# A fused Mamba, attention and mixture-of-experts kernel: one scan instruction per step, and five small operations handed to GpSimd

## The chip, the cores and the metric

The kernel runs on one core of one Trainium2 chip. The metric is the device time of one execution in microseconds (us). The engines that compute are TensorE (PE in the profile, PEld for its weight loads), VectorE (DVE), ScalarE (ACT) and GpSimd (POOL). SyncE (SP) issues the DMAs. Every engine works through its own list of instructions in order, and waits on semaphores where it needs what another engine makes.

## The reference

The input x has the shape (32, 128, 64, 22): 32 samples, 128 channels, and 64 sequences of 22 places. Each sample goes through three layers: a two-directional Mamba block with a layer norm and a residual sum, an additive attention over 1408 tokens, and a mixture of eight experts of which each token uses two. Cut to what the change touches:

```
def step(h, inp):                      # the Mamba recurrence, 22 places, state 16
    dt_l, B_l, C_l, u_l = inp
    dA = exp(dt_l[:, :, None] * A)
    h = dA * h + (dt_l * u_l)[:, :, None] * B_l[:, None, :]
    y = einsum('bds,bs->bd', h, C_l)
...
y = (y - mu) / sqrt(var + 1e-05) * ln_w + ln_b       # norm of the Mamba block, then added to x
...
router_probs = softmax(x @ router_w + router_b)
top_p, top_i = top_k(router_probs, 2)
top_p = top_p / sum(top_p)
```

## The kernel before

**Steps.** The recurrence is cut into units and steps. A unit is one chunk of 22 or 21 sequences (484 or 462 columns) in one direction; a sample has six. A unit has 16 steps, one for each group of 16 of the 256 inner channels. In a step the 128 partitions hold 16 channels times 8 of the 16 states, so the step has two halves, j = 0 and j = 1. There are 32 x 6 x 16 = 3,072 steps. Step K works like this:

- DMAs bring dt and dt*u of the step into `RR` (a ring of four steps).
- ScalarE makes dA for each half, `exp` (L893), from `RR` into a PSUM bank of its own: bank 2*(K%2)+j. It first waits until step K-2 has been contracted.
- GpSimd makes dt*u*B for both halves in one instruction, `dbu` (L836), into `DBU`. It waits for the scan of step K-2.
- VectorE scans each half in place, `scan` (L1222), and multiplies both by C into `HC`, `con` (L1232).
- TensorE sums four steps of `HC` over the states into bank 4, `add` (L1037).

The first column of every sequence is marked so that its dA is zero: the scan starts afresh there and runs over all sequences of a half in one go.

**The rest.** The other stages are laid between the steps. After a chunk of Mamba output comes a tail: `oc` copies it to `OB`, `st1` takes mean and variance on VectorE (helper `stats`, L1205 to L1211), `rs1` makes the inverse root on GpSimd (L874, with `ALU.pow`), `ow` multiplies by the norm's weight on GpSimd (L795), `xt` on TensorE transposes the input block `XB` into a PSUM bank and adds the norm's bias with a second matmul for each of the 3 or 4 blocks of 128 tokens (L1118, L1119), and `yn` on VectorE (L1294) puts it together in `T12`. Then `st2`, `rs2` and `xh` (GpSimd, L804) make the attention's input. There are three tails a sample, 96 in all, with 352 blocks. The attention's tanh on ScalarE is `th` (L951, tile `THS`), its sum over heads on TensorE `score` (L1085). The expert stage has `ms` and `rs3` (statistics again), `x3n` (GpSimd, L813), `lgv` (logits plus bias, their maximum, and the difference, VectorE, L1320 to L1324), `lexp` on ScalarE, `rank` on GpSimd, `gates` (VectorE, L1341 to L1346), and for each block `gx` (GpSimd, L844, tile `PR`) and `out` (TensorE).

**The order.** A planner, `arrange`, sets each engine's list before anything runs. It plays the jobs through with a written cost and a due time for each (`add(key, engine, us, due, ...)`); a free engine takes the ready job that is due first. DMA jobs have a written cost too: that of `XB`, job `xb`, is 1.0 us plus a lag of 2.0 us. On the chip the lists then run in that order, whatever the real durations are. Four samples form one pass of the outer loop, eight passes in all.

Of the kernel before, what the change touches and what calls it, by code (L numbers as in the profile page):

```python
# [13 lines left out]
P = 128  # L14
# [10 lines left out]
def hybrid_kernel(nc, x, in_wT, conv_wT, conv_b, xproj_w, xprojT, dt_wT, dt_b, Alog, Dp, out_w, fuseT,  # L25
# [32 lines left out]
    with ctx:  # L58
# [3 lines left out]
        def sem(name):  # L62
# [13 lines left out]
        lnb_ = sb("lnb", [ROW1 + 1, P])  # L76
# [32 lines left out]
        DBU = sb("DBU", [P, 2, NSH, CW])  # L109
# [27 lines left out]
        cb, ones, lnb = w_dt[ROW1:ROW1 + 1, :, :], CP[ROW1:ROW1 + 1, :], lnb_[ROW1:ROW1 + 1, :]  # L137
# [16 lines left out]
        DA_BANK, Y_BANK = 0, 4  # L154
# [10 lines left out]
        per_sample = ("v_link s_x s_xb gn_stats gn_avg gn_ev gn_var gn_rstd xn_ready x_ps x_th xc_ready z_ps z_th z_ready "  # L165
# [3 lines left out]
                      "oo_done t2_done var_x rstd_x x3_ready x3t_ps x3t_ev lg_ps lg_ev lg_ready pexp pg_ready "  # L169
                      "pt_ps pt_ev st_g ld_g gx_done out_ps out_ev s_out").split()  # L170
        sm = {name: sem(name) for name in per_sample}
        (v_link, s_x, s_xb, gn_stats, gn_avg, gn_ev, gn_var, gn_rstd, xn_ready, x_ps, x_th, xc_ready, z_ps, z_th, z_ready,
# [3 lines left out]
         oo_done, t2_done, var_x, rstd_x, x3_ready, x3t_ps, x3t_ev, lg_ps, lg_ev, lg_ready, pexp, pg_ready,  # L176
# [14 lines left out]

        def place(g):
            h, r = divmod(g, HALF)
            t, par = divmod(TURN[r], 2)
            return h, t, par
# [9 lines left out]
            (lnb[:, :], ln_b.unsqueeze(0)),  # L205
# [196 lines left out]
        def body(n, S, prev, first=False):  # L402
# [88 lines left out]
            def plan():  # L491
# [5 lines left out]
                if cur:  # L497
                    for K in range(STEPS):
# [5 lines left out]
                        add(("dbu", K), "pool", 2.15, K - 0.5, K >= 2 and ("scan", K - 2, 1) or None, K and ("dbu", K - 1) or None,  # L504
                            fresh and ("load", K, 1) or None, u and g == 0 and ("bl", u) or None)
                        for j in range(NSH):
                            add(("scan", K, j), "dve", 1.07, K + 0.3 * j, ("exp", K, j), ("dbu", K),
                                ("scan", K, 0) if j else K and ("scan", K - 1, 1) or None)
                        add(("con", K), "dve", 1.07, K + 0.8, ("scan", K, 1), u and g == 0 and ("cl", u) or None, K and ("con", K - 1) or None,
# [62 lines left out]
                for i, b in enumerate(tails):  # L572
# [10 lines left out]
                    add(("xt", i), "pe", 0.55 * nt, at + 2.5, ("rs1", i), ("xb", i), i and ("gr", i - 1) or None,  # L583
# [55 lines left out]
                for m, b in enumerate(moes):  # L639
# [9 lines left out]
                    add(("lexp", m), "act", 0.2, at + 3.5, ("lgv", m))  # L649
                    add(("ge", m), "dve", 0.1 * nt + 0.3, at + 3.1, ("lgv", m))  # L650
                    add(("rank", m), "pool", 0.5 * nt + 0.2, at + 3.3, ("ge", m))
                    add(("gates", m), "dve", 1.1, at + 4, ("lexp", m), ("rank", m))
                    add(("pt", m), "pe", 0.1 * nt, at + 4.5, ("gates", m), frees=("ptc", m))
# [35 lines left out]
            with nc.Block() as block:  # L689
# [88 lines left out]
                def _(pool):  # L778
# [8 lines left out]
                    for key in order["pool"]:  # L787
                        what = key[0]
                        if what == "ow":
# [3 lines left out]
                            if i >= 1:  # L793
                                pool.wait_ge(gr_ps, i)
                            pool.tensor_tensor(YN[:, 0:L].rearrange("p (t n) -> p t n", n=P), OB[:, 0:L].rearrange("p (t n) -> p t n", n=P),  # L795
                                               lnw[:, :].unsqueeze(1).broadcast_to([P, L // P, P]), ALU.mult).then_inc(ow_ready, 1)
                        if what == "xh":
# [8 lines left out]
                        if what == "x3n":  # L806
# [5 lines left out]
                            for k in range(len(BLOCKS[moes[m]])):  # L812
                                pool.tensor_scalar(X3[:, k * P:(k + 1) * P], T12[:, a + k * P:a + (k + 1) * P], mv[:, 2, k, 0:1],  # L813
                                                   rs[:, 2, k:k + 1], ALU.subtract, ALU.mult).then_inc(x3_ready, 1)
                        if what == "rank":
# [10 lines left out]
                        if what == "dbu":  # L826
# [7 lines left out]
                            if K >= 2:  # L834
                                pool.wait_ge(scan_done, NSH * (K - 1))
                            pool.tensor_tensor(DBU[:, K % 2, :, 0:w],  # L836
# [32 lines left out]
                        if what in ("rs1", "rs2", "rs3"):  # L869
# [3 lines left out]
                            pool.wait_ge((var_y, var_t, var_x)[j], i + 1)  # L873
# [7 lines left out]
                def _(act):  # L881
                    for key in order["act"]:
                        what = key[0]
                        if what == "exp":
# [8 lines left out]
                            act.activation(ps[:, DA_BANK + K % 2 * NSH + j, 0:w], RR[:, K // 2 % 2, 0, g % 2, 0:w], ACT.Exp,  # L893
# [112 lines left out]
                def _(pe):  # L1006
# [12 lines left out]
                    for key in order["pe"]:  # L1019
# [93 lines left out]
                        if what == "xt":  # L1113
                            i = key[1]
                            A = claim(key)
                            pe.wait_ge(s_xb, 16 * (i + 1))
                            for k in range(len(BLOCKS[tails[i]])):
                                pe.matmul(ps[:, A, k * P:(k + 1) * P], XB[:, k * P:(k + 1) * P], ident[:, :], start=True, stop=False)  # L1118
# [316 lines left out]
```

## Time and profile before

| what | value |
|---|---|
| median of 3 runs | 13712.06 us (13710.61 to 13730.85) |
| the profiled execution | 13734.97 us |
| its span | 13733.2 us |
| DVE busy | 11840.1 us (86%) |
| ACT busy | 11438.7 us (83%) |
| PE busy | 10715.1 us (78%) |
| POOL busy | 9731.9 us (71%) |
| mean DMA rate | 155 GB/s |

The profiled execution lies 0.17% above the median. No engine is busy all the time; the busiest, VectorE, has 1,893 us in which it waits. The profile gives for each group of instructions the busy time, the mean duration of one, and which instruction ended the idle time before it. A wait ends with the releaser that came last. The view of busy time by stretch gives for each stretch its limits and length in us, then the busy us (and the number of instructions) of PE, PEld, DVE, ACT and POOL, the granted TensorE clock, the DMA share and GB/s. The timeline gives start and length in us, engine, line, operation, tiles, shapes and count, and in brackets the idle time before it with what ended it.

### The profile page before, as it was taken

How to read it: one execution, taken by the hardware profiler on the slowest of the kernel's cores; microseconds unless marked ns; L12 is line 12 of the kernel's file. 1: busy time of each engine (PE TensorE's matmuls, PEld its weight loads, DVE VectorE, ACT ScalarE, POOL GpSimd, SP SyncE). 2: the span in 40 equal slices, each digit the busy share in tenths (PEclk: the TensorE clock that was granted, in tenths of full speed). 3: DMA queues.
4: the chain of work that ended last, by engine and by line, in shares of the span. 5: the costliest groups of instructions: out<-in, count | busy, mean ns of one | idle time of the engine just before them, and what ended most of it. 6: DMA issues, size and time to landing. Idle time of an engine off the chain costs nothing. (4 is left out here: it accounts for less than half of the span.)

```text
span 13733.2 us, 195878 instructions
## 1 busy us (share of the span) xinstructions
PE 10715.1 (78%) x60204; PEld 4759.1 (35%) x60204; DVE 11840.1 (86%) x15542; ACT 11438.7 (83%) x21393; POOL 9731.9 (71%) x6199
## 2 busy tenths in 40 slices
PE   4777777787777777878777887788777887778776
PEld 1333333333333333333333333333333333333333
DVE  7898888888889888898888988889888888898883
ACT  4888888888888888888888888888888888888886
POOL 5777777776777777777677777677777777777773
PEclk7888888888888888888888888888888888888887
DMA  4555555555555545555455555555555555555552
GB/s 137 158 159 163 160 157 157 164 154 156 157 156 165 158 154 157 155 163 161 150 160 157 158 162 153 156 157 160 160 156 156 159 162 151 160 155 160 160 155 73
DMA packets 1470403, 2133.17 MB, mean 155 GB/s; under 512 B 85555, under 2 KB 1447916, under 8 KB 1469294
## 3 DMA queue, kind: packets, MB, share of 16 engines
q1 hardware_dynamic: 1469294, 2120.00, 51.3%
q8 instruction: 499, 8.18, 0.3%
q14 instruction: 610, 5.00, 0.1%
HBM read 1898.05 MB, written 221.65 MB: 154 GB/s over the span
## 5 line engine op out<-in xcount | busy, mean ns | idle before, releaser
L836 POOL TENSOR_TENSOR DBU<-RR,BR 128x924 f32<-128x924 f32 (+1 forms) x3072 | 6700.5, 2187 | 2987.8 <-DVE ps L1222 2219.4
L1222 DVE TENSOR_TENSOR_SCAN ps<-ps,DBU 128x484 f32<-128x484 f32 (+1 forms) x6144 | 6709.9, 1128 | 920.2 <-ACT ps L893 501.3
L951 ACT ACTIVATE THS<-GR,FC 128x512 f32<-128x512 f32 (+6 forms) x10752 | 5764.4, 598 | 214.9 <-PE ps L1085 198.1
L893 ACT ACTIVATE ps<-RR,aneg 128x484 f32<-128x484 f32 (+1 forms) x6144 | 3804.7, 642 | 925.0 <-DVE HC L1232 782.9
L1085 PE MATMUL ps<-THS,w2b 128*32 128x512 f32 (+8 forms) x21504 | 2624.2, 561 | 1249.2 <-ACT THS L951 1098.8
L1232 DVE TENSOR_TENSOR HC<-ps,CR 128x924 f32<-128x924 f32 (+1 forms) x3072 | 3479.3, 1134 | 102.7 <-PE ps L1037 17.9
L1037 PE MATMUL ps<-HC,sel 128*32 128x484 f32 (+1 forms) x12288 | 1708.5, 678 | 377.3 <-DVE HC L1232 376.9
L1085 PEld LDWEIGHTS ps<-THS,w2b 128*32 128x32 f32 x21504 | 561.4, 116 | 2596.4 <-ACT THS L951 1669.3
L1049 PE MATMUL ps<-XP,w_conv 128*128 128x462 f32 (+1 forms) x3088 | 1405.2, 599 | 60.7 <-PEq L1377 30.6
L844 POOL TENSOR_TENSOR PR<-PR,X3T 128x1024 f32<-128x1024 f32 x352 | 832.5, 2365 | 196.3 <-DMA PR<-hand_g 194.4
L1037 PEld LDWEIGHTS ps<-HC,sel 128*32 128x32 f32 x12288 | 421.8, 125 | 1547.7 <-issue 951.4
L1049 PEld LDWEIGHTS ps<-XP,w_conv 128*128 128x128 f32 x3088 | 582.8, 198 | 865.1 <-issue 722.5
L1177 PE MATMUL ps<-PR,ew 128*128 128x128 f32 x5632 | 821.1, 309 | 0.0
L1177 PEld LDWEIGHTS ps<-PR,ew 128*128 128x128 f32 x5632 | 796.7, 226 | 0.0
L1099 PE MATMUL ps<-XH,EX 128*128 128x129 f32 x4224 | 653.7, 313 | 28.7 <-DVE XC L1253 14.6
L1099 PEld LDWEIGHTS ps<-XH,EX 128*128 128x128 f32 x4224 | 588.2, 220 | 168.8 <-issue 84.5
L910 ACT ACTIVATE TH<-ps 128x462 f32<-128x462 f32 (+1 forms) x772 | 421.0, 545 | 269.7 <-PE ps L1056 122.4
L1031 PE MATMUL ps<-XC,diag 128*128 128x462 f32 (+1 forms) x768 | 548.5, 806 | 4.0 <-DVE G L1244 4.0
L959 ACT ACTIVATE EX<-ps,b2c 128x512 f32<-128x512 f32 (+3 forms) x672 | 392.6, 584 | 160.5 <-PE ps L1085 159.8
L1064 PE MATMUL ps<-XC,w_cp 128*40 128x462 f32 (+1 forms) x772 | 428.6, 687 | 122.7 <-DVE XC L1253 99.2
L1056 PE MATMUL ps<-XP,w_z 128*128 128x462 f32 (+1 forms) x772 | 450.3, 684 | 94.5 <-DVE T L1294 34.7
L850 POOL TENSOR_TENSOR DT<-DT,SP 128x462 f32<-128x462 f32 (+1 forms) x386 | 447.9, 1182 | 42.2 <-ACT SP L940 40.4
(130 smaller groups left out, 10319.3 us busy)
## 6 DMA issues: line engine op xcount, KB each, us to landing
RR<-hand SPq DMA_DIRECT2D x4096, 231.0 KB
RR<-hand SPq DMA_DIRECT2D x2056, 242.0 KB
PR<-hand_g SPq DMA_DIRECT2D x352, 512.0 KB, 6.6
BR<-hand_bc SPq DMA_DIRECT2D x256, 231.0 KB
CR<-hand_bc SPq DMA_DIRECT2D x256, 231.0 KB
hand<-DT SPq DMA_DIRECT2D x128, 462.0 KB, 5.1
hand<-SP SPq DMA_DIRECT2D x128, 462.0 KB, 5.9
BR<-hand_bc SPq DMA_DIRECT2D x130, 242.0 KB
```

Of the source, the lines that this page charges most:

```text
L836: pool.tensor_tensor(DBU[:, K % 2, :, 0:w], RR[:, K // 2 % 2, 1, g % 2, 0:w].unsqueeze(1).broadcast_to([P, NSH, w]), BR[:, u % 2, :, 0:w], ...
L844: pool.tensor_tensor(PR[:, :, :], PR[:, :, :], X3T[:, k * P:(k + 1) * P].unsqueeze(1).broadcast_to([P, EXPERTS, P]), ALU.mult).then_inc(gx ...
L893: act.activation(ps[:, DA_BANK + K % 2 * NSH + j, 0:w], RR[:, K // 2 % 2, 0, g % 2, 0:w], ACT.Exp, scale=aneg[:, d, HALF * hb + 2 * t + pa ...
L951: act.activation(THS[:, t % RING, 0:width(p, q)], GR[:, start_of(p, q):edges(p)[1]], ACT.Tanh, bias=FC[:, 16 * kt + 4 * q + r:16 * kt + 4 ...
L1031: pe.matmul(ps[:, Y_BANK, 0:w], diag[:, d, h, :], XC[:, u % 2, h, 0:w], start=True, stop=False, skip_group_check=True)
L1037: last = pe.matmul(ps[32 * t:32 * t + 32, Y_BANK, 0:w], sel[:, par, :], HC[:, (QUAD * b + i) % NHC, j, 0:w], start=False, stop=(QUAD * r + ...
L1049: pe.matmul(o, w_conv[:, d, t, h * P:(h + 1) * P], taken(d, c, t), start=(t == 0), stop=False)
L1085: pe.matmul(ps[32 * q:32 * q + 32, S, at:at + L], w2b[:, r, :], THS[:, (t + q) % RING, 0:L], start=(r == 0), stop=(r == 3), skip_group_che ...
L1099: last = pe.matmul(ps[:, A, 0:P + 1], EX[:, at:at + P], XH[:, kt, :], start=(kt == 0), stop=(kt == it))
L1177: pe.matmul(o, ew[:, e, :], PR[:, e, :], start=False, stop=False)
L1222: dve.tensor_tensor_scan(a, a, DBU[:, K % 2, j, 0:w], 0.0, ALU.mult, ALU.add).then_inc(scan_done, 1)
L1232: dve.tensor_tensor(HC[:, K % NHC, :, 0:w], ps[:, DA_BANK + K % 2 * NSH:DA_BANK + K % 2 * NSH + NSH, 0:w], CR[:, u % 2, :, 0:w], ALU.mult) ...
```

## The change

1. **One scan.** The two halves' dA lie side by side in PSUM (`DA`, columns 0 to w and w to 2w of two neighbouring banks), `DBU` is flat as well, and one scan instruction goes over 924 or 968 columns. It waits for both `exp` of its step. The planner has one job `scan` of 2.0 us where it had two of 1.07 us.
2. **The variances' constant.** `stats` on VectorE ends with the means and variances. The sum with 1e-5 is made by GpSimd ahead of its `ALU.pow`, with a wait between the two.
3. **The logits' maximum** is still found by VectorE, but the difference is made by GpSimd (`lsub`).
4. **The gates' normalisation**: VectorE makes the reciprocal of the sum, GpSimd multiplies (`lmul`).
5. **The norm's bias** is added to `XB` by GpSimd (`xbl`) before the transpose, and `xt` loses its second matmul of each block.

```
-    dve.wait_ge(da_ready, NSH * K + j + 1)
-    a = ps[:, DA_BANK + K % 2 * NSH + j, 0:w]
-    dve.tensor_tensor_scan(a, a, DBU[:, K % 2, j, 0:w], 0.0, ALU.mult, ALU.add).then_inc(scan_done, 1)
+    dve.wait_ge(da_ready, NSH * (K + 1))
+    a = DA[:, K % 2, 0:NSH * w]
+    dve.tensor_tensor_scan(a, a, DBU[:, K % 2, 0:NSH * w], 0.0, ALU.mult, ALU.add).then_inc(scan_done, 1)
...
-    act.activation(ps[:, DA_BANK + K % 2 * NSH + j, 0:w], RR[:, K // 2 % 2, 0, g % 2, 0:w], ACT.Exp,
+    act.activation(DA[:, K % 2, w * j:w * (j + 1)], RR[:, K // 2 % 2, 0, g % 2, 0:w], ACT.Exp,
...
-    for j in range(NSH):
-        add(("scan", K, j), "dve", 1.07, K + 0.3 * j, ("exp", K, j), ("dbu", K), ...)
+    add(("scan", K), "dve", 2.0, K, ("exp", K, 1), ("dbu", K), K and ("scan", K - 1) or None)
...
-    dve.tensor_scalar(va[:, j, 0:nt], mv[:, j, 0:nt, 1], 1e-5, None, ALU.add).then_inc(done, 1)
+    then(pool.tensor_scalar(va[:, j, 0:nt], mv[:, j, 0:nt, 1], 1e-5, None, ALU.add))
...
+if what == "lsub":
+    pool.wait_ge(max_done, m + 1)
+    pool.tensor_tensor(LP[:, 0:nt, :], LG[:, 0:nt, :], MX[...] broadcast, ALU.subtract).then_inc(lg_ready, 1)
+if what == "lmul":
+    pool.wait_ge(inv_done, m + 1)
+    pool.tensor_tensor(LP[:, 0:nt, :], LP[:, 0:nt, :], MX[...] broadcast, ALU.mult).then_inc(pg_ready, 1)
+if what == "xbl":
+    pool.wait_ge(s_xb, 16 * (i + 1))
+    pool.tensor_scalar(XB[:, 0:L], XB[:, 0:L], lnb[:, 0:1], None, ALU.add).then_inc(xb_ready, 1)
...
+    add(("xbl", i), "pool", 0.35 * nt, at - 2, ("xb", i))
-    add(("xt", i), "pe", 0.55 * nt, at + 2.5, ("rs1", i), ("xb", i), ...)
+    add(("xt", i), "pe", 0.28 * nt, at + 2.5, ("rs1", i), ("xbl", i), ...)
...
-    pe.matmul(ps[:, A, k * P:(k + 1) * P], XB[:, k * P:(k + 1) * P], ident[:, :], start=True, stop=False)
-    last = pe.matmul(ps[:, A, k * P:(k + 1) * P], ones[:, 0:P], lnb[:, :], start=False, stop=True)
+    last = pe.matmul(ps[:, A, k * P:(k + 1) * P], XB[:, k * P:(k + 1) * P], ident[:, :], start=True, stop=True)
```

The planner's costs have changed, so the lists are laid anew. Two places follow.

VectorE's list at the start of a pass of the outer loop, before: the scans (L1222) come in pairs where no other job is laid between the halves, and `stats` ends with L1211.

```order
L1232 TENSOR_TENSOR HC<-ps,CR 128x968
L1222 SCALAR_TENSOR_TENSOR ps<-ps,DBU 128x484
L1205 BN_STATS st<-OB 128x6 x4
L1209 BN_AGGR mv<-st 128x2 x4
L1211 TENSOR_SCALAR va<-mv 128x4
L1222 SCALAR_TENSOR_TENSOR ps<-ps,DBU 128x484
L1232 TENSOR_TENSOR HC<-ps,CR 128x968
L1222 SCALAR_TENSOR_TENSOR ps<-ps,DBU 128x484 x2
```

The same place of the changed kernel, where L1241 is the scan, L1227 and L1231 the statistics and L1251 the contraction:

```order
L1251 TENSOR_TENSOR HC<-ps,CR 128x968
L1241 SCALAR_TENSOR_TENSOR ps<-ps,DBU 128x968
L1227 BN_STATS st<-OB 128x6 x4
L1231 BN_AGGR mv<-st 128x2 x4
L1251 TENSOR_TENSOR HC<-ps,CR 128x968
L1241 SCALAR_TENSOR_TENSOR ps<-ps,DBU 128x968
```

One scan stands where two stood; the statistics, which stood between the two halves of a step, now stand between the scan and the contraction of one, and the sum with the constant is gone.

GpSimd's list at the start of the same pass, before. `YN` is `ow`, `rs` the inverse root, `XH` is `xh`, `EX` the attention's mask.

```order
L836 TENSOR_TENSOR DBU<-RR,BR 128x968 x3
L795 TENSOR_TENSOR YN<-OB,lnw 128x512
L874 TENSOR_TENSOR rs<-va,mhalf 128x4
L836 TENSOR_TENSOR DBU<-RR,BR 128x968 x3
L874 TENSOR_TENSOR rs<-va,mhalf 128x4
L804 TENSOR_SCALAR XH<-T,mv,rs 128x128 x4
L868 TENSOR_TENSOR EX<-EX,above 128x128
L836 TENSOR_TENSOR DBU<-RR,BR 128x968 x2
```

The same place of the changed kernel (L858 is `dbu`, L806 `xbl`, L896 the sum with the constant, L897 the inverse root):

```order
L858 TENSOR_TENSOR DBU<-RR,BR 128x968 x3
L806 TENSOR_SCALAR XB<-XB,lnb 128x512
L800 TENSOR_TENSOR YN<-OB,lnw 128x512
L858 TENSOR_TENSOR DBU<-RR,BR 128x968
L896 TENSOR_SCALAR va<-mv 128x4
L897 TENSOR_TENSOR rs<-va,mhalf 128x4
L858 TENSOR_TENSOR DBU<-RR,BR 128x968 x2
L806 TENSOR_SCALAR XB<-XB,lnb 128x384
L896 TENSOR_SCALAR va<-mv 128x4
L897 TENSOR_TENSOR rs<-va,mhalf 128x4
L814 TENSOR_SCALAR XH<-T,mv,rs 128x128 x4
L858 TENSOR_TENSOR DBU<-RR,BR 128x968 x2
```

Besides the sums with the constant, two `xbl` have come in. The second, of 384 columns, belongs to the tail after this one: its DMA may only start when TensorE has read `XB` for this tail, and it stands ahead of this tail's second statistics, of `xh` and of the next two `dbu`.

## Rows read from the trace of the kernel before

**Rows 1.** The page, part 1: busy time of each engine, share, instructions.

```profile
PE 10715.1 (78%) x60204; PEld 4759.1 (35%) x60204; DVE 11840.1 (86%) x15542; ACT 11438.7 (83%) x21393; POOL 9731.9 (71%) x6199
```

**Rows 2.** Busy time by stretch: two of one sample's six units, and the sum of six.

```profile
4318.30:4385.90 67.60, 49.34 (x252) 15.65 (x251) 61.04 (x67) 62.18 (x106) 47.33 (x32) 0.80 0.50 152
4385.90:4449.60 63.70, 51.10 (x290) 21.73 (x289) 57.41 (x70) 61.34 (x108) 49.67 (x29) 0.95 0.55 182
...
sum 408.90, PE 326.21 PEld 145.58 DVE 367.18 ACT 357.76 POOL 303.69; mean PE 54.37 PEld 24.26 DVE 61.20 ACT 59.63 POOL 50.62
```

**Rows 3.** DVE's waits over the whole span: total us, times, longest.

```profile
DVE ps L1222 <- ACT ps L893: 501.3, 466, 7.6
DVE ps L1222 <- POOL DBU L836: 413.8, 176, 32.8
DVE T L1294 <- PE ps L1119: 224.0, 86, 8.2
```

**Rows 4.** Groups by form, DVE: the scans; busy us, mean ns, idle before.

```profile
L1222 DVE TENSOR_TENSOR_SCAN ps<-ps,DBU 128x462 f32<-128x462 f32 x4096 | 4409.2, 1113 | 648.9 <-ACT ps L893 380.4 <-POOL DBU L836 263.9
L1222 DVE TENSOR_TENSOR_SCAN ps<-ps,DBU 128x484 f32<-128x484 f32 x2048 | 2300.7, 1158 | 271.3 <-POOL DBU L836 149.8 <-ACT ps L893 120.9
```

**Rows 5.** Timeline: two scans of one step back to back, of 462 and 484 columns.

```profile
4379.87 2.22 DVE L1222 TENSOR_TENSOR_SCAN ps<-ps,DBU 128x484 f32<-128x484 f32 x2
...
4396.78 2.13 DVE L1222 TENSOR_TENSOR_SCAN ps<-ps,DBU 128x462 f32<-128x462 f32 x2
```

**Rows 6.** Groups, DVE: the three operations that the change moves off it.

```profile
L1211 DVE TENSOR_SCALAR va<-mv 128x4 f32<-128x4 f32 (+1 forms) x288 | 164.8, 572 | 9.9
...
L1346 DVE TENSOR_TENSOR LP<-LP,MX 128x32 f32<-128x32 f32 (+1 forms) x96 | 63.2, 658 | 3.3
L1324 DVE TENSOR_TENSOR LP<-LG,MX 128x32 f32<-128x32 f32 (+1 forms) x96 | 62.7, 653 | 3.3
```

**Rows 7.** Timeline: a one-column DVE operation, GpSimd's beside it, and an unhindered L1211.

```profile
7010.49 2.15 POOL L836 TENSOR_TENSOR DBU<-RR,BR 128x924 f32<-128x924 f32 x1 [1.05 <-DVE ps L1222]
...
7011.60 1.06 DVE L1367 SCALAR_TENSOR_TENSOR gsm<-gsm,gm 128x1 f32<-128x1 f32 x1
...
7029.57 0.17 DVE L1211 TENSOR_SCALAR va<-mv 128x4 f32<-128x4 f32 x1
```

**Rows 8.** Groups, PE: the second matmul of xt.

```profile
L1119 PE MATMUL ps<-lnb,CP 1*128 1x128 f32 x704 | 215.7, 395 | 0.0
```

**Rows 9.** Timeline around one yn: the end of xt, and yn.

```profile
4847.06 0.80 PE L1118 MATMUL ps<-ident,XB 128*128 128x128 f32 x2
...
4847.78 0.79 PE L1119 MATMUL ps<-lnb,CP 1*128 1x128 f32 x2
...
4848.79 0.86 DVE L1294 SCALAR_TENSOR_TENSOR T<-YN,rs,ps 128x128 f32<-128x128 f32 x3 [4.27 <-PE ps L1119]
```

**Rows 10.** Waits of ScalarE and of GpSimd on VectorE.

```profile
POOL DBU L836 <- DVE ps L1222: 2219.4, 1602, 6.2
...
ACT ps L893 <- DVE HC L1232: 782.9, 551, 8.2
```

**Rows 11.** Timeline, ACT: a step's two exps together, and two with a tanh between.

```profile
4382.43 1.22 ACT L893 ACTIVATE ps<-RR,aneg 128x462 f32<-128x462 f32 x2 [0.71 <-DMA RR<-hand]
...
4398.71 0.63 ACT L893 ACTIVATE ps<-RR,aneg 128x462 f32<-128x462 f32 x1
...
4399.89 0.63 ACT L893 ACTIVATE ps<-RR,aneg 128x462 f32<-128x462 f32 x1
```

**Rows 12.** Groups by form, POOL: the nearest to what it gets.

```profile
L813 POOL TENSOR_SCALAR X<-T,mv,rs 128x128 f32<-128x128 f32 x352 | 275.9, 799 | 123.4 <-DMA out<-X 118.2
...
L795 POOL TENSOR_TENSOR YN<-OB,lnw 128x512 f32<-128x512 f32 x64 | 81.6, 1276 | 25.7 <-ACT OB L967 25.5
...
L861 POOL MEMSET DT<- 128x42 f32 x128 | 24.0, 188 | 7.6
```

**Rows 13.** DMA issues: KB, and median us to landing.

```profile
XB<-in_x SPq DMA_DIRECT2D x64, 256.0 KB, 5.7
```

More of the change, by code:

```diff
@@ L108, in hybrid_kernel @@
         TH = sb("TH", [P, CW])
-        DBU = sb("DBU", [P, 2, NSH, CW])
+        DBU = sb("DBU", [P, 2, NSH * CW])
         CR = sb("CR", [P, 2, NSH, CW])
@@ L503, in plan @@
                                 fresh and ("load", K, 0) or None, ("exp", K, 0) if j else K and ("exp", K - 1, 1) or None)
-                        add(("dbu", K), "pool", 2.15, K - 0.5, K >= 2 and ("scan", K - 2, 1) or None, K and ("dbu", K - 1) or None,
+                        add(("dbu", K), "pool", 2.15, K - 0.5, K >= 2 and ("scan", K - 2) or None, K and ("dbu", K - 1) or None,
                             fresh and ("load", K, 1) or None, u and g == 0 and ("bl", u) or None)
-                        for j in range(NSH):
-                            add(("scan", K, j), "dve", 1.07, K + 0.3 * j, ("exp", K, j), ("dbu", K),
-                                ("scan", K, 0) if j else K and ("scan", K - 1, 1) or None)
-                        add(("con", K), "dve", 1.07, K + 0.8, ("scan", K, 1), u and g == 0 and ("cl", u) or None, K and ("con", K - 1) or None,
+                        add(("scan", K), "dve", 2.0, K, ("exp", K, 1), ("dbu", K), K and ("scan", K - 1) or None)
+                        add(("con", K), "dve", 1.07, K + 0.8, ("scan", K), u and g == 0 and ("cl", u) or None, K and ("con", K - 1) or None,
                             K >= NHC and ("add", (K - NHC) // QUAD) or None)
@@ L582, in plan @@
                     add(("xb", i), "sp", 1.0, at - 6, i and ("xt", i - 1) or None)
-                    add(("xt", i), "pe", 0.55 * nt, at + 2.5, ("rs1", i), ("xb", i), i and ("gr", i - 1) or None,
+                    add(("xbl", i), "pool", 0.35 * nt, at - 2, ("xb", i))
+                    add(("xt", i), "pe", 0.28 * nt, at + 2.5, ("rs1", i), ("xbl", i), i and ("gr", i - 1) or None,
                         moe_of(s - 1, b) is not None and ("out", moe_of(s - 1, b), nt - 1) or None, frees=("yn", i))
@@ L648, in plan @@
                     add(("lgv", m), "dve", 0.6, at + 3, ("lg", m))
-                    add(("lexp", m), "act", 0.2, at + 3.5, ("lgv", m))
+                    add(("lsub", m), "pool", 0.2, at + 3.1, ("lgv", m))
+                    add(("lexp", m), "act", 0.2, at + 3.5, ("lsub", m))
                     add(("ge", m), "dve", 0.1 * nt + 0.3, at + 3.1, ("lgv", m))
                     add(("rank", m), "pool", 0.5 * nt + 0.2, at + 3.3, ("ge", m))
-                    add(("gates", m), "dve", 1.1, at + 4, ("lexp", m), ("rank", m))
-                    add(("pt", m), "pe", 0.1 * nt, at + 4.5, ("gates", m), frees=("ptc", m))
+                    add(("gates", m), "dve", 0.9, at + 4, ("lexp", m), ("rank", m))
+                    add(("lmul", m), "pool", 0.2, at + 4.2, ("gates", m))
+                    add(("pt", m), "pe", 0.1 * nt, at + 4.5, ("lmul", m), frees=("ptc", m))
                     add(("ptc", m), "act", 0.6, at + 5, ("pt", m))
@@ L834, in _ @@
                             if K >= 2:
-                                pool.wait_ge(scan_done, NSH * (K - 1))
-                            pool.tensor_tensor(DBU[:, K % 2, :, 0:w],
+                                pool.wait_ge(scan_done, K - 1)
+                            pool.tensor_tensor(halves(DBU[:, K % 2, 0:NSH * w]),
                                                RR[:, K // 2 % 2, 1, g % 2, 0:w].unsqueeze(1).broadcast_to([P, NSH, w]),
```

53 lines of the change are left out of this document (30 added, 23 removed).

## The prediction

> **What bounds the kernel now.** I began with the busy shares of the page [rows 1]: VectorE 86%, ScalarE 83%, TensorE 78%, GpSimd 71% of 13733.2 us. None is full, and two are close together, so the next view is the busy time by stretch [rows 2]. The reader is to see two things in it. Over one sample of 408.9 us VectorE is busy for 367.2 us (90%) and ScalarE for 357.8 us (87%). And the split moves: in one of the six units ScalarE has 61.3 of 63.7 us (96%) and VectorE 57.4, in the one before it VectorE has 61.0 and ScalarE 62.2 of 67.6 us. VectorE leads on the whole, and ScalarE sets the pace in one or two units of six.
>
> Then the waits of VectorE [rows 3]: 501.3 us for a half's exp, 413.8 us for dbu, 224.0 us for the end of xt in 86 of the 96 tails. In turn ScalarE waits 782.9 us for a contraction to free a dA bank, and GpSimd 2219.4 us for a scan to free `DBU` [rows 10]. So exp, dbu, scan and contraction wait for each other in a ring with two steps in flight, and time taken off VectorE is worth more than time taken off another engine, but not its full size.
>
> **The change part by part.**
>
> *The scan.* The means of 462 and 484 columns are 1113 and 1158 ns [rows 4]: 2.05 ns a column. By that slope one scan of 924 columns takes 1113 + 462 x 2.05 = 2060 ns, and one of 968 takes 2150 ns. Two back to back take 2.13 and 2.22 us [rows 5]. Each step gives back 0.07 us, and 3,072 steps 215 us. The trace has no scan this long; if it took as long as the pair, the gain would be 0. I take 215, since the slope comes from the same instruction.
>
> *Three operations off VectorE.* Their rows say 164.8 + 63.2 + 62.7 = 291 us [rows 6]. The reader should not take this for their work: an unhindered sum with the constant takes 0.17 us, the mean is 572 ns. The timeline shows what happens. An operation on one column starts at 7011.60 and ends at 7012.66; GpSimd's dbu beside it ends at 7012.64 [rows 7]. It stood until GpSimd was done. What leaves VectorE therefore takes its standing with it, and the whole 291 us go, not the 480 x 0.17 = 82 us of work.
>
> By the Trainium skill (SBUF — State Buffer, "Who interferes with whom") this is a lock: a VectorE instruction with two inputs in SBUF, or one that uses both port pairs, and a GpSimd instruction that reads SBUF exclude each other for a whole instruction. By the same rule more work on GpSimd means more standing for the VectorE operations that stay. The trace bears the first half out; by the second, the 203 to 664 us that GpSimd gains below, on 9731.9, would lengthen standing of that size by 2 to 7%, which is under 20 us and changes nothing here.
>
> *xt.* TensorE loses 215.7 us [rows 8]. That matters where VectorE waits for it. Two matmuls to a block start 0.72 us after the two before them (4847.06, 4847.78), and yn starts as soon as the last has ended, after 4.27 us of idling [rows 9]. Without them xt is 3 x 0.72 = 2.2 us shorter with three blocks and 2.9 us with four at that clock; the mean wait is 224.0/86 = 2.6 us. The gain lies between 0 (if the new wait for xbl takes its place) and 224 us; I take 150.
>
> So 215 + 291 + 150 = 656 us are taken off VectorE's busy and waiting time. How much of it reaches the end? At most all. The least would be nothing, if ScalarE took over everywhere. ScalarE's 357.8 us a sample at the 96% of its fullest unit would need 372 us, and the relief of 656/32 = 20.5 us a sample leads to 388 us, so there is room on the whole. There is none in the unit with 63.7 us, and 3 us in that with 67.6 us. In the others part of the relief becomes waiting for exp, dbu or a load. I choose six tenths: 394 us.
>
> *What it costs: the second exp.* One scan must wait for both exps, where the first half could start on one. The second ends 1.22 - 0.63 = 0.59 us after the first where they run together, and 1.18 us where the planner put a tanh between (4398.71 to 4399.89) [rows 11]. VectorE waits for an exp 466 times now [rows 3]; 466 x 0.59 = 275 us. Where the second exp today ends under the first scan no row shows a wait, so the outer bound is two units of six with 1.18 us a step: 1,024 x 1.18 = 1208 us. The lower bound is nothing. The delays do not add up, though: once VectorE has started 0.6 us late, the next exps are there before it asks. So a run of such steps costs one delay. With five runs a sample, 160 x 0.59 = 94 us; I take 100.
>
> *What it costs: GpSimd.* It has 4,001 us idle and gets, at the nearest rows [rows 12], between a memset of 0.19 us and 0.80 us for each of 288 sums with the constant and 192 small products (91 to 384 us), and for xbl between 1.28 us, a product of 512 columns, and 4 x 0.80 us, the tensor-scalar over four blocks; three quarters of that with three blocks (113 to 281 us). That is 203 to 664 us of work, hidden as long as it comes where GpSimd waits for a scan. What need not be hidden is a wait. xbl waits for the DMA of `XB`, which lands 5.7 us after its issue [rows 13], where the planner counts 3.0 us, and this DMA starts only when TensorE has read `XB` for the tail before. At the place shown above, the next tail's xbl stands ahead of the second statistics' root, of xh and of the next dbu. There GpSimd stands for some us, and then scans wait for dbu. The bounds are 0 and 96 x 5.7 = 547 us. About a third of the xbl stand at such a place, and dbu runs ahead of the scans by up to two steps, so I take 1.5 us each: 150 us. lsub and lmul lengthen the way to the gates by a dbu in progress, which no step waits for.
>
> *The sum.* 13735 - 394 + 100 + 150 = 13591 us for a profiled execution. The one shown is 23 us above the median, so the median comes to **13570 us**, 1.0% faster.
>
> **The rivals.**
>
> *The relief goes through.* If eight tenths of 656 us (525) reach the end and the two costs are 50 us each, it is 13712 - 425 = 13290 us. For it speaks that VectorE is over 88% busy in most units; against it the ring with ScalarE.
>
> *Nothing to measure.* If ScalarE takes four tenths more (relief 250 us) and the costs stay at 250 us: 13710 us. For it speaks that ScalarE's share is only 3 points lower.
>
> *GpSimd stands for XB: slower.* The mechanism is the late landing above. It decides from (394 - 100)/96 = 3.1 us of VectorE's time for each xbl. At 4.5 us each (432 us) the time is 13712 - 394 + 100 + 432 = 13850 us. For it speaks the landing of 5.7 us and the place in the list; against it that GpSimd waits 1,602 times for a scan, so that it is mostly ahead.
>
> *The late scan: slower.* In the 1,024 steps of the two units with a full ScalarE each scan would have to lose (394 - 150)/1024 = 0.24 us for the gain to be gone. At 0.35 us (358 us) it is 13712 - 394 + 150 + 358 = 13826 us. Against it: a full ScalarE loses nothing when VectorE is late, except through the freed bank.
>
> **How the numbers follow.** The forecast has 0.45, the full relief 0.20, no change 0.12, the wait for XB 0.14, the late scan 0.09. The range reaches from a little under the full relief to the slower cases' price, 13270 to 13850 us, and leaves out a tenth on each side; the likeliest case's own range is 13450 to 13670. A difference of 0.2% (27 us) is about what a measurement of this kernel can tell. Faster by more than that has 0.45 + 0.20 = 0.65, within it 0.12, slower 0.23.
>
> **What the profile of the changed kernel would show.** The scan's two forms at 2.06 and 2.15 us. The three moved operations absent on VectorE, and its busy time near 11840 - 215 - 291 = 11334 us. The wait of yn for xt from 224 to under 100 us. The wait of the scan for exp above 501 us by some 100, that for dbu above 414 us by about 150, and GpSimd with a wait for the DMA of `XB` that it does not have now. The forecast is wrong if the wait for XB is over 300 us and its scans wait behind it, if the waits for exp more than double, if the long scan costs as much as the pair, or if the tensor-scalar over `XB` takes over 3.2 us.

## The result: 1.27% slower, and the profile after

The changed kernel takes 13895.14 us (median of 4 runs, 13886.31 to 13902.7) against 13715.58 us for the kernel before: a ratio of 1.0127, with a 95% interval of 1.0115 to 1.0139. The forecast was 13570 us with a range up to 13850 us. It was wrong in sign and in size, and the time lies above the range.

The page of the profiled execution of the changed kernel (span 13892.8 us), part 1, answers to [rows 1]:

```profile
PE 10493.8 (76%) x59500; PEld 4559.4 (33%) x59500; DVE 11491.4 (83%) x11990; ACT 11486.9 (83%) x21393; POOL 10000.6 (72%) x6775
```

VectorE is busy for 349 us less, TensorE for 221 us less. GpSimd is busy for 269 us more. Busy time fell on the engine that led, and yet the span grew by 160 us: the waits of VectorE grew from 1,893 to 2,401 us. Which waits, the list of VectorE's waits after says, against [rows 3]:

```profile
DVE ps L1241 <- ACT ps L916: 1133.1, 589, 33.7
DVE ps L1241 <- POOL DBU L858: 444.2, 201, 9.3
DVE FC L1326 <- PE ps L1162: 182.2, 56, 8.7
...
DVE T L1313 <- PE ps L1141: 22.2, 14, 4.5
```

The reader is to see the first line: the scan's wait for exp went from 501.3 to 1133.1 us. The prediction had named a doubling of this wait as a sign that it is wrong. The wait for dbu rose by only 30 us. A part of this is a change of name. Both kernels have one long wait of the scan in their first 300 us. Before, it is the 32.8 us of [rows 3], put down to dbu, and after, it is the 33.7 us above, put down to exp. Without it exp rose from 501 to 1099 us and dbu from 381 to 444 us. The wait of `FC` for TensorE rose too, from 57.1 to 182.2 us. The wait of yn for xt, 224.0 us before, is 22.2 us.

Where this comes up by stretch, the same sample shows, against [rows 2] (the first three of its six units, and the sum):

```profile
4311.80:4387.50 75.70, 52.22 (x328) 26.90 (x330) 61.87 (x79) 57.03 (x114) 58.17 (x42) 0.80 0.49 149
4387.50:4456.40 68.90, 51.97 (x266) 17.07 (x258) 60.07 (x48) 63.89 (x108) 47.58 (x30) 0.83 0.54 153
4456.40:4523.70 67.30, 54.04 (x286) 22.24 (x283) 56.39 (x54) 64.28 (x112) 48.85 (x30) 0.87 0.53 166
...
sum 422.90, PE 324.65 PEld 141.33 DVE 358.92 ACT 358.29 POOL 311.96; mean PE 54.11 PEld 23.56 DVE 59.82 ACT 59.72 POOL 51.99
```

The sample took 408.9 us and takes 422.9, with the same 358 us of ScalarE. The first unit grew most, to 75.7 us from this one before:

```profile
4251.60:4318.30 66.70, 56.80 (x365) 27.14 (x364) 63.23 (x97) 59.23 (x119) 52.78 (x33) 0.90 0.53 166
```

VectorE had 63.23 of 66.7 us there and has 61.87 of 75.7, and ScalarE is not full in either. The two units where it nearly is grew by 1.3 and 3.6 us, and ScalarE's own work in those stretches by 1.7 and 2.9. So 9.0 of this sample's 14.0 us lie where no engine is full. VectorE's list of waits that end in that stretch has 5.1 us in all before, and after

```profile
DVE FC L1326 <- PE ps L1162: 7.6, 1, 7.6
DVE ps L1241 <- POOL DBU L858: 7.1, 1, 7.1
DVE ps L1241 <- ACT ps L916: 5.6, 1, 5.6
```

Only the third is the wait for exp, so this unit's loss is not that wait alone.

The scan's two forms after, groups by form, against [rows 4]:

```profile
L1241 DVE TENSOR_TENSOR_SCAN ps<-ps,DBU 128x924 f32<-128x924 f32 x2048 | 4265.8, 2083 | 922.1 <-ACT ps L916 727.3 <-POOL DBU L858 189.9 <-issue 2.1
...
L1241 DVE TENSOR_TENSOR_SCAN ps<-ps,DBU 128x968 f32<-128x968 f32 x1024 | 2224.6, 2172 | 661.4 <-ACT ps L916 405.8 <-POOL DBU L858 254.3
```

One long scan takes 2083 and 2172 ns, 1% over the 2060 and 2150 ns of the slope, and 0.05 us under the pair of [rows 5].

What such a wait looks like, from ScalarE's timeline of the changed kernel:

```profile
4503.40 0.63 ACT L916 ACTIVATE ps<-RR,aneg 128x462 f32<-128x462 f32 x1
4503.97 0.70 ACT L974 ACTIVATE THS<-GR,FC 128x512 f32<-128x512 f32 x1
4504.58 0.63 ACT L916 ACTIVATE ps<-RR,aneg 128x462 f32<-128x462 f32 x1
```

and from VectorE's at the same place:

```profile
4505.31 2.09 DVE L1241 TENSOR_TENSOR_SCAN ps<-ps,DBU 128x924 f32<-128x924 f32 x1 [3.27 <-ACT ps L916]
4507.44 1.12 DVE L1251 TENSOR_TENSOR HC<-ps,CR 128x924 f32<-128x924 f32 x1
```

VectorE has been idle for 3.27 us. The first half's dA was there at 4504.03, but the scan starts at 4505.31, behind the second exp. By [rows 4] a scan of the first half takes 1.11 us; starting there it would have been over at about 4505.2, before this one began.

Three operations that stayed on VectorE, groups before:

```profile
L1342 DVE SCALAR_TENSOR_TENSOR LP<-RK,LP 128x32 f32<-128x32 f32 (+1 forms) x96 | 43.4, 452 | 3.3
L1374 DVE TENSOR_SCALAR XP<-XL,gm,gsm 128x1408 f32<-128x1408 f32 x33 | 42.7, 1293 | 0.8 <-POOL gsm L878 0.7
L1335 DVE TENSOR_TENSOR PR<-LG 128x256 f32<-128x256 f32 (+1 forms) x96 | 41.0, 427 | 0.0
```

and after:

```profile
L1359 DVE SCALAR_TENSOR_TENSOR LP<-RK,LP 128x32 f32<-128x32 f32 (+1 forms) x96 | 117.4, 1223 | 3.3
L1352 DVE TENSOR_TENSOR PR<-LG 128x256 f32<-128x256 f32 (+1 forms) x96 | 91.0, 948 | 0.0
L1389 DVE TENSOR_SCALAR XP<-XL,gm,gsm 128x1408 f32<-128x1408 f32 x33 | 80.1, 2426 | 2.1 <-issue 1.4 <-POOL gsm L901 0.7
```

Their work is the same; together they are busy for 161 us more. With the scans' 220 us less and the 291 us moved away this is close to VectorE's 349 us: 220 + 291 - 161 = 350. Smaller groups differ too and nearly cancel.

The timelines show what lengthens `LP`. In the changed kernel, GpSimd's dbu and the operation beside it:

```profile
438.20 2.15 POOL L858 TENSOR_TENSOR DBU<-RR,BR 128x924 f32<-128x924 f32 x1
438.74 1.66 DVE L1359 SCALAR_TENSOR_TENSOR LP<-RK,LP 128x24 f32<-128x24 f32 x1
```

The same operation in the kernel before:

```profile
425.61 0.18 DVE L1342 SCALAR_TENSOR_TENSOR LP<-RK,LP 128x24 f32<-128x24 f32 x1
```

Beside a dbu that ends at 440.35 it takes 1.66 us and ends at 440.40; with none beside it, 0.18 us. In the changed kernel 94 of its 96 instances start while a dbu runs, and all 94 end within 0.06 us of that dbu's end. Before, 70 start so, and 38 end so.

On GpSimd the new work is small, groups of the changed kernel:

```profile
L806 POOL TENSOR_SCALAR XB<-XB,lnb 128x512 f32<-128x512 f32 (+1 forms) x96 | 141.2, 1470 | 105.8 <-DMA XB<-in_x 105.5
L896 POOL TENSOR_SCALAR va<-mv 128x4 f32<-128x4 f32 (+1 forms) x288 | 68.6, 238 | 17.5 <-DVE mv L1231 17.2
```

### The profile page after: what moved, and what is told of

Same layout as the page of the kernel before. It is cut to its first block and busy times, and to the rows that moved or that the text cites. A ratio compares the mean times of both kernels' runs of the same rounds, so it can differ in the third digit from the quotient of the medians.

```text
span 13892.8 us, 191494 instructions
## 1 busy us (share of the span) xinstructions
PE 10493.8 (76%) x59500; PEld 4559.4 (33%) x59500; DVE 11491.4 (83%) x11990; ACT 11486.9 (83%) x21393; POOL 10000.6 (72%) x6775
## 5 line engine op out<-in xcount | busy, mean ns | idle before, releaser
L858 POOL TENSOR_TENSOR DBU<-RR,BR 128x924 f32<-128x924 f32 (+1 forms) x3072 | 6725.7, 2193 | 2929.4 <-DVE ps L1241 2416.8
L1241 DVE TENSOR_TENSOR_SCAN ps<-ps,DBU 128x924 f32<-128x924 f32 (+1 forms) x3072 | 6490.4, 2113 | 1583.5 <-ACT ps L916 1133.1
L1251 DVE TENSOR_TENSOR HC<-ps,CR 128x924 f32<-128x924 f32 (+1 forms) x3072 | 3477.5, 1132 | 77.9 <-PE ps L1060 3.0
L1060 PE MATMUL ps<-HC,sel 128*32 128x484 f32 (+1 forms) x12288 | 1666.5, 666 | 507.4 <-DVE HC L1251 504.4
L1072 PE MATMUL ps<-XP,w_conv 128*128 128x462 f32 (+1 forms) x3088 | 1434.0, 609 | 93.2 <-PEq L1392 30.8
L1060 PEld LDWEIGHTS ps<-HC,sel 128*32 128x32 f32 x12288 | 378.5, 122 | 1683.9 <-issue 867.1
L1199 PE MATMUL ps<-PR,ew 128*128 128x128 f32 x5632 | 869.8, 321 | 0.0
L1199 PEld LDWEIGHTS ps<-PR,ew 128*128 128x128 f32 x5632 | 847.2, 238 | 0.0
L1054 PE MATMUL ps<-XC,diag 128*128 128x462 f32 (+1 forms) x768 | 503.7, 745 | 8.0 <-DVE G L1263 8.0
L1095 PE MATMUL ps<-CP,w_dt 41*128 41x462 f32 (+1 forms) x772 | 430.7, 648 | 81.5 <-DVE T L1313 78.4
```

The lines of the kernel that those rows point to most:

```text
L858: pool.tensor_tensor(halves(DBU[:, K % 2, 0:NSH * w]), RR[:, K // 2 % 2, 1, g % 2, 0:w].unsqueeze(1).broadcast_to([P, NSH, w]), BR[:, u % ...
L1054: pe.matmul(ps[:, Y_BANK, 0:w], diag[:, d, h, :], XC[:, u % 2, h, 0:w], start=True, stop=False, skip_group_check=True)
L1060: last = pe.matmul(ps[32 * t:32 * t + 32, Y_BANK, 0:w], sel[:, par, :], HC[:, (QUAD * b + i) % NHC, j, 0:w], start=False, stop=(QUAD * r + ...
L1072: pe.matmul(o, w_conv[:, d, t, h * P:(h + 1) * P], taken(d, c, t), start=(t == 0), stop=False)
L1199: pe.matmul(o, ew[:, e, :], PR[:, e, :], start=False, stop=False)
L1241: dve.tensor_tensor_scan(a, a, DBU[:, K % 2, 0:NSH * w], 0.0, ALU.mult, ALU.add).then_inc(scan_done, 1)
```

## The experiments

Each ratio is to runs of the kernel before on the same chip, with its 95% interval.

### The scan alone, the moves alone

The theory is that the scan loses by its wait for the second exp. The rivals are GpSimd's new work, and the planner's new lists. `e1_scan_only` has the one scan per step as changed, and takes the moves back: `lsub`, `lmul`, `xbl` and the constant are as before.

> The merged scan alone: everything else (the constant, the maximum, the gates, the bias) as in the kernel before. Theory 1, the scan waits for the second exp: slower than before by 1.5 to 3% (13920 to 14130 us), since the whole loss is here and the moves give something back; the scan's wait for exp is near 1100 us as in the changed kernel (1133) and not near 501. Theory 2, GpSimd's new work delays the rest: no slower than before, 13560 to 13720 us. Theory 3, both cost about half: 13800 us.

Measured: 14009.04 us, 1.0222 (1.0197 to 1.0246), in the range of theory 1. The scan's wait for exp is 945.0 us, between the 501 of before and the expected 1100.

`e2_moves_only` takes the scan back:

```
-a = DA[:, K % 2, 0:NSH * w]                        # one scan
+a = ps[:, K % 2 * NSH + j, 0:w]                    # for j in (0, 1), each with its own wait
```

> Two scans per step, each half in its own bank, and all four small operations on GpSimd as in the changed kernel. Theory 1: faster than before by 0.5 to 2% (13440 to 13640 us), with the scan's wait for exp near 501 us. Theory 2: slower than before by about 1% (13800 to 13900 us), and the wait of VectorE for GpSimd's dbu well above 414 us.

Measured: 13576.8 us, 0.9903 (0.9879 to 0.9928). The scan's wait for exp is 567.0 us. The two parts multiply to 1.0123, and the whole change has 1.0127. So the moves gain 1%, and the scan, with the lists that come with it, loses 2.2%. That GpSimd's work makes the kernel slower is refuted.

### The wait, the instruction and the lists apart

`e3_scan_old_order` is the scan alone in the old lists:

```
 for j in range(NSH): add(("scan", K, j), "dve", 1.07, K + 0.3 * j, ...)   # planned as two
+if what == "scan" and key[2] == NSH - 1:                                  # issued once, at the second's place
```

> The merged scan alone, but every engine's list is that of the kernel before: the planner still lays two scans, and the one scan is issued where the second stood. Theory 1a, the wait itself costs: slower than before by 1% or more, like the scan-only kernel. Theory 1b, the new lists cost (the planner's single job of 2.0 us puts other work between exp, scan and contraction): within 0.3% of before or faster, 13560 to 13750 us.

Measured: 13817.9 us, 1.0082 (1.0056 to 1.0108), between the two expectations: part of the loss is there without any new list, and 1.4% more comes with them (1.0222/1.0082).

`w1_wait_both` has neither a new list nor a merged instruction:

```
-dve.wait_ge(da_ready, NSH * K + j + 1)
+dve.wait_ge(da_ready, NSH * (K + 1))
```

> The kernel before with one wait changed: the first of the two scans of a step also waits for the second exp. No instruction is merged, moved or added, and all lists are the old ones. If the wait itself is what the merged scan costs: slower than before by 1 to 2% (13830 to 13970 us), more than the merged scan in the old lists (13818 us), because the merged scan also gives back up to 135 us of VectorE's busy time. If the loss came from the long instruction or the shared banks instead: within 0.3% of before.

Measured: 13863.26 us, 1.0094 (1.0077 to 1.0111). That is just under the 1 to 2% expected. This one wait costs all that the one scan costs in the old lists. VectorE's waits of this run, and then of `e3_scan_old_order`, where the merged scan stands in the same lists:

```profile
DVE ps L1222 <- ACT ps L893: 804.5, 532, 33.9
```

```profile
DVE ps L1242 <- ACT ps L914: 736.9, 566, 33.2
```

501 us became 805, and 737 with the merged scan; some 33 us of each rise are the long first wait, which is put down to exp here too. The intervals of 1.0094 and 1.0082 overlap: what the shorter instruction gives back in time is not measurable, though VectorE is busy for 11704.9 us with it against 11826.5.

Where this wait by itself costs time, the same sample of `w1_wait_both` shows (its first, third and fifth unit, and the sum), against 66.7 and 63.7 us before, and this fifth unit of before:

```profile
4521.20:4593.00 71.80, 57.75 (x375) 32.78 (x366) 62.87 (x93) 55.67 (x113) 60.34 (x40) 0.86 0.62 185
```

```profile
4311.70:4378.40 66.70, 57.12 (x366) 27.15 (x364) 63.29 (x97) 59.20 (x119) 52.72 (x33) 0.90 0.54 166
...
4446.10:4511.80 65.70, 52.73 (x289) 22.47 (x288) 57.46 (x71) 62.49 (x110) 50.43 (x28) 0.92 0.56 180
...
4584.20:4659.70 75.50, 62.24 (x379) 34.71 (x370) 64.01 (x94) 55.82 (x113) 60.44 (x41) 0.80 0.58 176
sum 416.50, PE 332.91 PEld 147.84 DVE 367.75 ACT 358.11 POOL 303.38; mean PE 55.49 PEld 24.64 DVE 61.29 ACT 59.69 POOL 50.56
```

Of 7.6 us lost, 3.7 lie in the fifth unit, where no engine is full, and 2.0 in the third, where ScalarE has 95%. The first, which grew by 9.0 us in the changed kernel, takes as long as before. What it lost there comes with the rest of the change or with the new lists, and not with this wait.

`w3_after_old_lists` is the whole change, planned with two scans and issued as one, as in `e3_scan_old_order`:

> The changed kernel with all its moves, but the planner lays two scans and the one scan is issued where the second would stand. By the parts so far (merged scan in old lists 1.0082, moves alone 0.9903) the product is 0.9984: 13640 to 13720 us. If the moves and the merged scan hinder each other, it stays above 13780 us.

Measured: 13718.73 us, 0.999 (0.998 to 1.0). The parts multiply: 1.0082 x 0.9903 = 0.9984. With lists planned for two scans the whole change costs nothing; planned for one it has 1.0127.

### What in the new lists costs

`e4_after_exps_early` changes one number of the changed kernel:

```
-add(("exp", K, j), "act", 0.58, K - 0.98 + 0.3 * j, ...
+add(("exp", K, j), "act", 0.58, K - 1.6 + 0.3 * j, ...
```

> The changed kernel with one number changed: both exps of a step are due 0.62 of a step earlier (K - 1.6 in place of K - 0.98), so that ScalarE puts tanh behind them. Theory 1: the scan's wait for exp falls well under 1133 us and the time falls by 0.5 to 1.5% from that of the changed kernel (to 13690 to 13830 us). If the late exp comes from the ring (the bank is freed too late) and not from the tanh ahead of it, the time stays within 0.3% of 13895 us. Theory 2: no change either.

Measured: 13808.7 us, 1.0071 (1.0048 to 1.0095). Better than the changed kernel, as expected, with the wait for exp at 857.8 us. But its control, `w4_moves_exps_early`, the same number on two scans with the moves, says that this isn't a cure:

> Two scans, all moves, and both exps due 0.62 of a step earlier. If exps behind tanh are a general loss, 0.3 to 1% faster than the moves alone (13440 to 13540 us). If the earlier exps only help where one scan needs both, no different from the moves alone (13540 to 13620 us).

Measured: 13864.84 us, 1.0097 (1.008 to 1.0113), against 0.9903 with the old due time. Neither expectation held. With these due times one scan (1.0071) and two (1.0097) cannot be told apart, where with the old ones (1.0127 and 0.9903) they are 2.3% apart: the price of the one scan hangs on the lists that it stands in.

`w2_after_con_first` lays the contraction right behind its scan more often:

```
-add(("con", K), "dve", 1.07, K + 0.8, ("scan", K), ...
+add(("con", K), "dve", 1.07, K + 0.05, ("scan", K), ...
```

> The changed kernel with the contraction due at K + 0.05 in place of K + 0.8, so that the planner lays it right behind its scan more often (628 in place of 547 of the 768 steps written out). If work between scan and contraction, which keeps the dA bank taken, is what the new lists cost: 0.4 to 1.2% faster than the changed kernel (13730 to 13840 us). If not: within 0.3% of 13895 us.

Measured: 13988.26 us, 1.0184 (1.0158 to 1.0211): slower still, where 0.4 to 1.2% faster or no change was expected. In the traces, VectorE does other work between scan and contraction in 887 of 3,072 steps of the changed kernel, in 616 of this one and in 588 before. With nearly all that the new lists had added gone, the loss is larger: nothing speaks for this work as the cause.

`r1_before_scan_cost` tests chance. It is the kernel before with other lists:

```
-add(("scan", K, j), "dve", 1.07, K + 0.3 * j, ...
+add(("scan", K, j), "dve", 1.04, K + 0.3 * j, ...
```

> The kernel before with one planner number changed: 1.04 us for each scan in place of 1.07. Not one instruction differs, only the lists. If newly laid lists cost or gain by chance, the time moves by 0.5% or more either way (13560 to 13630 or 13760 to 13900 us); if the 1.4% between the scan-only kernel in new and in old lists comes from the single scan job, this stays within 0.4% of before.

Measured: 13771.65 us, 1.0057 (1.0035 to 1.0079). A list laid anew can cost half a per cent with no instruction changed.

`r2_scan_only_cost214` is the scan alone with 2.14 in place of 2.0:

> The scan-only kernel with the planner's cost of the one scan at 2.14 us in place of 2.0 (the trace has 2.08 to 2.17 us). If the lists lose because the planner takes the scan for shorter than it is: 0.5 to 1.5% faster than the scan-only kernel (13800 to 13940 us). If a single job is bad in itself: within 0.4% of its 1.0222. If the lists are chance, anything between 1.005 and 1.03.

Measured: 13963.3 us, 1.02 (1.018 to 1.0219). The written cost makes no difference that can be told from that of the scan-only kernel.

`x1_scan_exps_together` is the scan alone with both exps due together, and `x2_two_exps_together` the kernel before with the same:

```
-"act", 0.58, K - 0.98 + 0.3 * j
+"act", 0.58, K - 0.98 + 0.001 * j
```

> The merged scan alone, with both exps of a step due together (K - 0.98), so that the planner lays a tanh between them in 72 of the 768 steps written out in place of 247. If the tanh between the two exps is what makes the single scan late: at most half of the scan-only kernel's loss is left, 1.002 to 1.012 (13720 to 13860 us). If it is the first half's head start itself: 1.015 to 1.025.

> The control: the kernel before, two scans, with the same due times for the exps and nothing else. If the due times are only a fix for the single scan: within 0.6% of before, the spread that new lists alone have shown. If they help as such: faster than before, and then the comparison with the kernel above gives the scan's own price.

Measured: 14068.15 us, 1.0257 (1.024 to 1.0274), and 13713.4 us, 0.9989 (0.9979 to 0.9999). The tanh between the exps, which the timeline above invites to blame, is not what makes the new lists worse. In the traces it stands between a step's exps in 942 of 3,072 steps of the scan-only kernel and in 159 here, and the loss is larger.

`y1_scan_only_due03` is the scan alone with the scan due at K + 0.3, so that small jobs go ahead of it:

> The merged scan alone, with the scan due at K + 0.3 in place of K, so that small VectorE jobs that others wait for (XC, the gate, the bias of FC) are laid ahead of it, as the old lists have them ahead of the second half. If the long job holding these up is the 1.4% that the new lists add: 1.008 to 1.014 (13830 to 13910 us), and TensorE's wait for XC (177 us, 99 before) falls. If not: 1.018 to 1.028.

Measured: 13958.15 us, 1.0189 (1.0172 to 1.0206). TensorE's wait for `XC` fell as expected (99.2 us before, 128.1 us here, 177.5 us in the scan-only kernel), the time hardly. TensorE's waits of the kernel before, of the changed one and of this one:

```profile
PE ps L1064 <- DVE XC L1253: 99.2, 64, 10.5
```

```profile
PE ps L1087 <- DVE XC L1272: 214.1, 108, 11.1
```

```profile
PE ps L1083 <- DVE XC L1271: 128.1, 81, 9.4
```

So five sets of lists with one scan and no moves have 1.0082 (the old ones) and 1.0189, 1.02, 1.0222 and 1.0257 (new ones), while three sets with two scans have 1.0, 0.9989 and 1.0057. That all four new lists with one scan are worse than the old ones, by 1.1 to 1.7%, is shown; why is for the most part left open.

A part of it can be seen. In the scan-only kernel the merged scan saves its 220 us, and VectorE is still busy for 11843.9 us, as before (11840.1). Small operations eat the saving. Two of its groups, which take 62.7 [rows 6] and 43.4 us before:

```profile
L1342 DVE TENSOR_TENSOR LP<-LG,MX 128x32 f32<-128x32 f32 (+1 forms) x96 | 141.3, 1472 | 3.3
L1360 DVE SCALAR_TENSOR_TENSOR LP<-RK,LP 128x32 f32<-128x32 f32 (+1 forms) x96 | 108.0, 1125 | 3.3
```

With `XP` (42.7 to 88.3 us) and `va` (164.8 to 197.2) they take 221 us more. In the old lists (`e3_scan_old_order`) VectorE is busy for 11704.9 us. So this standing can make up at most 139 of the 191 us by which the scan-only kernel is slower than that run. In the other three new lists VectorE is busy for 11748 to 11760 us, only 44 to 55 more, and their loss is as large. TensorE's granted clock doesn't go with the loss either: it is 0.842 before, 0.836 in the scan-only kernel and 0.844 in the slowest, `x1_scan_exps_together`.

### Which of the moves gains

All with two scans: `p_va` has only the variances' constant on GpSimd, in the old lists; `p_xbl` only the norm's bias; `p_gates` only the logits' difference and the gates' normalisation; `p_gates_xbl` the last two; `y2_two_scans_va_xbl` the first two.

> Two scans, and of the moves only the variances' constant on GpSimd. The planner has no job for it, so all lists are the old ones. It takes 165 us of VectorE's busy time away (most of it standing beside GpSimd's instructions) and adds 69 us to GpSimd. If that relief counts: 0.3 to 0.9% faster (13610 to 13690 us). If the standing moves on to other VectorE instructions: within 0.2%.

Measured: 13688.51 us, 0.9985 (0.9971 to 1.0), within 0.2%. But the standing did not move on, as that expectation had it: VectorE is busy for 143 us less (11697.6), and waits for 2,010 us in place of 1,893. What was taken off its work became waiting.

> Two scans, and only the norm's bias on GpSimd: xt without its second matmul, GpSimd with one tensor-scalar for each tail. If the shorter xt is where the moves gain: 0.990 to 0.996 (13560 to 13640 us), and the wait of yn for xt falls from 224 to under 80 us. If GpSimd standing for XB eats it: within 0.3% of before or slower.

Measured: 13614.44 us, 0.9925 (0.9908 to 0.9941). That is in the range of the first expectation. VectorE's wait of yn in this run, with GpSimd's sum now ahead of xt:

```profile
DVE T L1315 <- PE ps L1140: 32.5, 33, 4.5
```

> Two scans, and only the logits' difference and the gates' normalisation on GpSimd. They take 126 us off VectorE and add 51 to GpSimd: 0.995 to 0.999 if that counts, and with the kernel above the product should be near the 0.9907 of both together.

Measured: 13759.36 us, 1.0036 (1.0023 to 1.0049), slower than before. Neither half of the expectation held: the product with `p_xbl` is 0.9961, and both together have 0.9907:

> Two scans, and of the moves only the difference, the normalisation and the bias on GpSimd, with the planner's new jobs. If the moves' gains add up, what is left of 0.9903 after the constant: 0.9925 to 0.997 (13625 to 13690 us). If the waits of GpSimd for XB cost more than xt gives back: slower than before.

Measured: 13567.54 us, 0.9907 (0.9888 to 0.9927), better than the 0.9925 to 0.997 expected.

> Two scans, the variances' constant and the bias on GpSimd, the gates as before: the two parts that were not slower by themselves (0.9985 and 0.9925). If they add up: 0.991 (13600 us), no worse than all moves (0.9903). If all the gain is xt's: 0.9925.

Measured: 13589.66 us, 0.9918 (0.9901 to 0.9934). Both readings of the expectation, 0.991 and 0.9925, lie in this interval, so it doesn't tell whether the constant adds to the bias. The gates' move is within what new lists alone do. Four versions beat both kernels by 0.7% or more: the moves without the scan (0.9903), the bias with the gates (0.9907), the bias with the constant (0.9918) and the bias alone (0.9925). Their intervals overlap, and the bias is in all of them.

## Why the prediction was wrong

**What bounds the kernel.** The ring of exp, dbu, scan and contraction is there in the waits. I read from it that time off VectorE is worth six tenths of its size. For the scan's part and for the constant's the runs show next to nothing.

**The scan's relief.** Right as busy time: 215 us expected, 6709.9 - 6490.4 = 220 us measured, and the forms within 1.1%. Wrong as time: six tenths of it, 129 us, were to reach the end. In the old lists 0.12% or 16 us did (1.0082 with the merged scan against 1.0094 without), and the two intervals overlap.

**The second exp.** The step was "a run of such steps costs one delay", and with it 100 us. The wait alone costs 0.94% of 13712, or 129 us: the term was nearly right in size. Its account was not. The scan's wait for exp was to rise by some 100 us, and it rose by 303 us in that run, 33 of them by the change of name. The waits for exp and dbu together rose by 222 us, and the time by 131.

**The lists.** Here the forecast failed most. I had treated the planner's lists as given and put no term on them. With one scan job they are laid anew, and that costs another 1.4%, or 190 us. So the scan costs 1.0222, or 304 us, where I had a gain of 129 - 100 = 29. The difference of 333 us is the lists (190), the relief that didn't come (113) and the delay (29). The lists' 190 us are as much as the whole change lost, and why they cost it stays open for the most part.

The rival "The late scan: slower" named the waiting for the second exp and gave it 0.09. Its place was right in part: by the stretches of `w1_wait_both` above, 2.0 of 7.6 us are lost in a unit where ScalarE has 95%, which the argument that I held against it says shouldn't lose, and the larger part where no engine is full, which it doesn't speak of.

**The moves.** I had 441 us, six tenths of which is 265, less 150 us for GpSimd: -115 us. Measured: 0.97% or -133 us. That the sum came out is luck: its terms were wrong in opposite directions. The three operations were to give six tenths of 291, or 175 us. The variances' constant, 165 us of them, gave 0.15% or 21 us, and the gates gave nothing. Against that the 150 us for GpSimd were not due. The bias alone gave 0.75% or 103 us, with all that GpSimd's part of it costs, where I had six tenths of 150 less 150, a loss of 60; its wait fell from 224 to 32.5 us. Time in which VectorE stands beside GpSimd is worth far less than six tenths here. By `p_va` most of it leaves VectorE's busy time and becomes waiting.

**The operations that stay.** The three groups shown above (`LP`, `PR`, `XP`) went from 127 to 289 us, where I had under 20 us for all that stays. GpSimd's added work is not what does most of this. With the scan alone and no move (`e1_scan_only`) `LP` already takes 108.0 us and `XP` 88.3; with the constant alone moved, in the old lists (`p_va`), `XP` stays at 41.3 us, `LP` at 43.3 and `PR` at 39.4. What changes is which operations the lists put beside a dbu of 2.2 us: 94 of the 96 `LP` stand until its end, where 38 did. The rule of the Trainium skill (SBUF — State Buffer, "Who interferes with whom"), that a VectorE instruction with two inputs in SBUF and a GpSimd instruction that reads SBUF exclude each other, agrees with the trace here: `LP` has two such inputs. What I drew from it, 2 to 7% by GpSimd's added work, looked at the wrong quantity. Only `PR` grows with the moves: it takes 84.8 us in `e2_moves_only` and 39.4 with the scan alone.

**GpSimd standing for XB.** This step was wrong too, on the safe side. The wait is there, 105.5 us in 34 cases in the changed kernel and 86.5 us in 22 with the bias alone (`p_xbl`). There the scan's wait for dbu is 414.1 us, as before, and the kernel is faster by 0.75%. With all moves and two scans it is 88 us more than before. So the price lies between nothing and those 88 us, and no 150 us were due.

## What to carry to other kernels

Joining two instructions that each wait for their own producer into one that waits for both trades a fixed cost, 50 to 70 ns a step here, for the first half's head start. Test the wait by itself first: changing one wait of the old kernel, with no other edit, showed 0.94% of loss here. And where a planner lays the order, keep the old lists as one arm of each experiment, and change a number that means nothing as another, since a list laid anew moved this kernel by 0.6% with no instruction changed, and by up to 2% with one due time.

The gain lay in a place that the profile names plainly: VectorE waiting for a TensorE stage of which half could be done elsewhere. A group's mean well above what one of its instances takes unhindered is no sign of a gain by moving it: taken away, the constant's time here mostly became waiting.

## What was not expected of the hardware

One tensor-scalar of GpSimd with a single operation over 512 columns takes 1579 ns and over 384 columns 1253 ns, against 799 ns for one of 128 columns with two operations [rows 12]. Four small ones would have taken twice as long. This is from the groups by form of the changed kernel:

```profile
L806 POOL TENSOR_SCALAR XB<-XB,lnb 128x512 f32<-128x512 f32 x64 | 101.1, 1579 | 16.2 <-DMA XB<-in_x 16.0
...
L806 POOL TENSOR_SCALAR XB<-XB,lnb 128x384 f32<-128x384 f32 x32 | 40.1, 1253 | 89.6 <-DMA XB<-in_x 89.5
```

And a scan across the border of two PSUM banks, with ScalarE having written its second half over that border, runs at the rate of one within a bank: 2083 ns for 924 columns, where the slope says 2060.
